# Attention and experts on one core: two projections moved over a stage boundary, a key tile moved in the drain, the last output split

## The chip, the core and the metric

The kernel runs on one core of a Trainium2 chip. The time is device time in microseconds from start to end of one execution. Engines are named as in the profile: PE is TensorE, DVE is VectorE, ACT is ScalarE, POOL is GpSimd, SP is SyncE; SP computes nothing here and issues transfers. DMA issued from POOL is in the queue called software_dynamic, DMA issued from SP in the one called hardware_dynamic.

## What is computed

The input is 8 sequences of 512 tokens with 512 features. Cut to what matters:

```python
xn = layernorm(x)
q, k, v = (split_heads(xn @ W.T) for W in (Wq, Wk, Wv))        # 16 heads of 32
q, k = rope(q), rope(k)
attn = softmax(causal(q @ k.T / sqrt(32)))
attention = merge_heads(attn @ v) @ Wo.T
# experts: 64, each token routed to 4, at most 64 tokens for each
# sequence b has its own batch, all in one layernormed list
routed = scatter_add(w * down(silu(gate(x_e)) * up(x_e)))
shared = (silu(xn @ sh_gate) * (xn @ sh_up)) @ sh_down
out = x + attention + routed + shared
```

Routing is over all 4096 tokens together, so an expert's list is complete only when the last sequence has been routed.

## The kernel before

`build` runs two blocks of code, `stage_one` and `stage_two`. Each is a block with one instruction stream for each engine, and at its end all engines meet in a barrier before the next one begins (line 82 in the traces stands for the stage's context).

**Stage one** goes over the 8 sequences: normalisation, transposition of the normalised rows into `xT` (a high and a low part of each number, so a product is three matmuls, `three_products`, line 50, of 12 matmuls for 4 chunks), the router's logits, the shared expert (PSUM banks `gt`, `up`, `yb`), the ranks of the tokens within the experts (`tp` banks, lines 580 to 590), and the list entries: POOL writes for each sequence 16 indirect transfers into the table `slots` (`list_entry`, line 74). For the last sequence these 16 are issued only in stage two (line 826). SP stores `xT` of every sequence but the last to memory (line 241), loads the four attention weights one by one into `stage` (line 244), and ACT and DVE split them into parts (`wa_hi`, `wa_lo`). `xT` of the last sequence stays where it is, and stage two begins with that sequence.

**The start of stage two.** SP first adds START to each of 40 counters, one instruction each, and NT to `wo_ready` (lines 785 to 787), then loads the `cos` and `sin` tables (788, 789), then the first expert pair's weights, and waits for the 16 list entries to load the table (810 to 812). PE waits for `wo_ready` (1297), makes the first query projection (`project_first`, into bank 0 of `ring`), then for each further tile a projection (`project`, 1270) followed by the transposition of the tile before (`turn`, 1165). DVE rotates each tile in between (`rope`, 1016). Ahead of the seventh rotation DVE waits for the table (1092) and makes the expert rows from it, on which POOL's first gather waits.

**Each sequence** has 4 groups of 4 heads. A group's scores are computed twice (`scores` for the row maxima, `scores_t` for the exponentials), in three fills of the four `ring` banks; ACT exponentiates each fill (`exps`, 925), POOL masks the diagonal (`causal`, 861), PE makes the sums of the weights in `sum_bank` and the weighted values in `o_bank` (`sums` 1238, `values` 1229, both through `heads` 1219, key tiles in the order 0, 1, 3, 2, with the first to start the accumulation and the last to stop it). DVE inverts the sums in two halves (`inverse` 1071), scales (`heads_scaled` 1078), and with ACT splits the result (`heads_out`, `heads_low`). The expert pairs' matmuls are written in between. All orders are written out by hand, the same for every sequence.

**The drain** is what PE does after the last `scores_t` of a sequence (lines 1357 to 1373): the output projection (`output`, 1282) over the first two head groups for token tiles 1, 2 and 3, with the last group's `sums` and `values` between them, then the third group, the first projection of the next sequence, the last group, and the down projection of the next expert pair. `output(1, ...)` needs the `ring` bank that the last exponential reads. The last group's `sums` wait for `o_inv` (both halves of the group before inverted) and for the masked tiles; its `values` wait for `o_ready` (the group before scaled). ACT copies the four finished tiles into `wo_out` (988 to 993): the first after `wo_full`, then a wait for the last tile, then the other three. POOL adds them to the output rows by one accumulating transfer of 1 MB (893), after all four copies and after the scatters of this sequence.

Of the kernel before, what the change touches and what calls it, by code (L numbers as in the profile page):

```python
# [19 lines left out]
ALU = mybir.AluOpType  # L20
ACT = mybir.ActivationFunctionType
# [23 lines left out]
EPS = 1e-5  # L45
KOFF = (0, 512, 1024, 896)
PW = 1280


def three_products(nc, out, left, right, chunks):  # L50
# [8 lines left out]
def build(nc, d):  # L59
    with ExitStack() as whole:  # L60
        def sbw(name, shape, dt=F32):
            return whole.enter_context(nc.sbuf_tensor(name, shape, dt))

        ident = sbw("ident", [P, P])
        xT = [sbw(f"xT_{a}", [P, KC, S], F32R) for a in "hl"]
        w_parts = [sbw(f"w_{'hl'[a]}", [P, 4, KC, H], F32R) for a in range(2)]

        row_u = sbw("row_u", [P, 2, NT * TOPK], U32)
        entry = sbw("entry", [P, 2, NT * TOPK, 2])
        stage_one(nc, d, ident, w_parts, xT, row_u, entry)  # L70
        stage_two(nc, d, ident, w_parts, xT, row_u, entry)


def list_entry(nc, d, row_u, entry, u, k):
# [3 lines left out]
        in_=entry[:, u, k, :], in_offset=None)  # L78


def stage_one(nc, d, ident, w_parts, xT, row_u, entry):
    with ExitStack() as ctx:
        def sb(name, shape, dt=F32):
            return ctx.enter_context(nc.sbuf_tensor(name, shape, dt))
# [11 lines left out]
        def banks(name, n):  # L96
            return [ctx.enter_context(nc.psum_tensor(f"{name}{j}", [P, 512], F32)) for j in range(n)]

        tp, gt, up, yb = banks("tp", 2), banks("gt", 2), banks("up", 2), banks("yb", 2)

        stage = sb("stage", [P, 2, KC * H])
        sg = [sb(f"sg_{a}", [P, KC, I], F32R) for a in "hl"]
# [108 lines left out]
        @block.sync  # L211
        def _(sp):
            def load_x(i, u):
                sp.dma_start(x_in[:, u], xv[bass.ds(2 * i + u, 1)].rearrange("o p t c -> p (o t) c"))\
                    .then_inc(x_loaded[u], 16)

            def store_xn(n):
                sp.wait_ge(xn_ready, START + n + 1)
                sp.dma_start(xnv[bass.ds(n, 1)].rearrange("o p t c -> p (o t) c"), xn[:]).then_inc(xn_stored, 16)

            load_x(0, 0)
            for s in counts:
                sp.sem_inc(s, START)
            for t, name in CONSTS:
                sp.dma_start(t[:], d[name]).then_inc(const_in, 16)
            for n, (src, parts, width) in enumerate(weights):
                if n >= 2:
                    sp.wait_ge(w_hi, n - 1)
                    sp.wait_ge(w_lo, n - 1)
                sp.dma_start(staged(n), src).then_inc(w_loaded[n % 2], 16)  # L230
            load_x(0, 1)
            sp.dma_start(d["out"][T:T + CAP, :], d["zeros"]).then_inc(init_done, 16)
            store_xn(0)
            sp.wait_ge(w_lo, NW)

            def sequence(i, u, after):
                n = 2 * i + u
                if after:
                    sp.wait_ge(xT_lo, START + KC * (n + 1))
                    for a in range(2):  # L240
                        sp.dma_start(d["xT"][n, a].bitcast(F32), xT[a][:].bitcast(F32)).then_inc(xT_stored, 16)
                if u == 0:
                    sp.wait_ge(wa_lo, START + i)
                    sp.dma_start(stage[:, 0].rearrange("p (k n) -> p k n", k=KC),
                                 wTv[bass.ds(i, 1)].rearrange("o p k n -> p (o k) n")).then_inc(wa_loaded, 16)
                if after:
# [50 lines left out]
        def _(act):  # L297
# [16 lines left out]
            def sequence(i, u, after):  # L314
                n = 2 * i + u
                b, full = tp_use(i, u, TP_LOGITS)
                act.wait_ge(tp_full, full)
                act.wait_ge(logits_read, START + n)
                nc.scalar.activation(lg_part[:], b[:].rearrange("p (t e) -> p t e", t=NT)[:, :, E:2 * E],
                                     ACT.Copy).then_inc(lg_part_ready, 1)  # L320
                for c in range(IC):
                    m = IC * u + c
                    act.wait_ge(gu_full, START + 2 * IC * i + m + 1)
                    act.wait_ge(hT_lo, START + 2 * IC * i + max(m - 1, 0))
                    nc.scalar.activation(h[:, m % 2], gt[m % 2][:], ACT.Tanh, scale=0.5).then_inc(tanh_ready, 1)
                    act.wait_ge(h_ready, START + 2 * IC * i + m + 1)
                    if c == 0:
                        act.wait_ge(y_full, START + NT * n)
                    nc.scalar.activation(hT[0][:, c], h[:, m % 2], ACT.Copy).then_inc(hT_hi, 1)
                    if c == 0:  # L330
                        act.wait_ge(ex_in, START + n + 1)
                        nc.scalar.activation(ex[:], ex[:], ACT.Exp).then_inc(ex_ready, 1)
                if after:
                    x_high(i + u, 1 - u)
                if u == 0:

                    act.wait_ge(wa_loaded, START + 16 * (i + 1))
                    nc.scalar.activation(w_parts[0][:, bass.ds(i, 1)].rearrange("p o k n -> p (o k n)"), stage[:, 0],
                                         ACT.Copy).then_inc(wa_hi, 1)
# [4 lines left out]
        def _(dve):  # L344
# [59 lines left out]
            def sequence(i, u, after):  # L404
# [8 lines left out]
                def gate(c):  # L413
                    m = IC * u + c
                    dve.wait_ge(tanh_ready, START + 2 * IC * i + m + 1)
                    hb = h[:, m % 2]
                    link(nc.vector.scalar_tensor_tensor(out=hb, in0=hb, scalar=1.0, in1=gt[m % 2][:],
                                                        op0=ALU.add, op1=ALU.mult))
                    nc.vector.scalar_tensor_tensor(out=hb, in0=hb, scalar=0.5, in1=up[m % 2][:],
                                                   op0=ALU.mult, op1=ALU.mult)\  # L420
                        .then_inc(h_ready, 1)
                    dve.wait_ge(hT_hi, START + 2 * IC * i + m + 1)
# [90 lines left out]
        def _(pe):  # L513
# [16 lines left out]
            def sequence(i, u, after):  # L530
# [13 lines left out]
                for c in range(IC):  # L544
# [1 line left out]
                    pe.wait_ge(w_lo, 3)  # L546
                    pe.wait_ge(h_ready, START + 2 * IC * i + max(m - 1, 0))
                    for w, bank in ((sg, gt), (su, up)):
                        last = three_products(nc, bank[m % 2][:], lambda a, k: w[a][:, k, c * P:(c + 1) * P],
                                              lambda a, k: xT[a][:, k], range(KC))  # L550
                    last.then_inc(gu_full, 1)
                if after:
# [42 lines left out]
def stage_two(nc, d, ident, w_parts, xT, row_u, entry):  # L595
    with ExitStack() as ctx:
        def sb(name, shape, dt=F32):
            return ctx.enter_context(nc.sbuf_tensor(name, shape, dt))
# [1 line left out]
        def sem(name):  # L600
            return ctx.enter_context(nc.semaphore(name))

        counts = []

        def count(name):

            counts.append(sem(name))
            return counts[-1]

        def bank(name):  # L610
            return ctx.enter_context(nc.psum_tensor(name, [P, 512], F32))

        ring = ctx.enter_context(nc.psum_tensor("ring", [P, 4, 512], F32))
        o_bank, sum_bank = bank("o_bank"), bank("sum_bank")
        ea, eb = bank("ea"), bank("eb")

# [165 lines left out]

        @block.sync
        def _(sp):
            for s in counts:
                sp.sem_inc(s, START)
            sp.sem_inc(wo_ready, NT)  # L787
            sp.dma_start(cos[:], d["cos"]).then_inc(const_in, 16)
            sp.dma_start(sin[:], d["sin"]).then_inc(const_in, 16)

# [31 lines left out]
        def _(pool):  # L822
# [18 lines left out]
            def sequence(i, more):  # L841
# [37 lines left out]
                for g in range(NG + 1):  # L879
# [8 lines left out]
                        add_expert(g, 1)  # L888
                    if g < NG and (g + 2 < PAIRS or more):
                        gather(i, g + 2)  # L890
                pool.wait_ge(wo_ready, START + NT * (i + 2))
                pool.wait_ge(added, FIRST + 16 * (ADDS * i + 2 * PAIRS))
                nc.gpsimd.dma_start(ov[B - 1 - i], wo_out[:],
                                    accum_op=ALU.add).then_inc(added, 16)

            all_sequences(sequence, pool)
            pool.wait_ge(added, FIRST + 16 * ADDS * B)

        @block.scalar
        def _(act):  # L900
# [14 lines left out]
            def sequence(i, more):  # L915
# [72 lines left out]
                heads_out(NG - 1)  # L988
                act.wait_ge(wo_full, START + i + 1)
                wo_copy(0)  # L990
                act.wait_ge(*full(i, "wo", NT - 1))
                for t in range(1, NT):
                    wo_copy(t)

            all_sequences(sequence, act)
# [132 lines left out]
        def _(pe):  # L1128
# [29 lines left out]
            def sequence(i, more):  # L1158
# [152 lines left out]
                for g in range(NG + 1):  # L1311
# [117 lines left out]
```

## Time and profile before

| | |
|---|---|
| time, median of 3 runs | 1402.78 us (1401.52 to 1407.05) |
| the profiled execution's own time | 1405.54 us |
| its span, first to last instruction | 1403.5 us |
| mean granted TensorE clock | 0.981 |
| PE busy | 1319.1 us, 94% |
| DVE busy | 853.5 us, 61% |
| ACT, POOL busy | 396.2 us, 389.5 us, 28% each |

A busy share is an average over stages with different limits. The granted clock is the part of TensorE's full speed that was let through: 1.00 is 2.4 GHz, 0.50 is 1.2 GHz. In the rows further down a row of a timeline has the start in us, the duration in us, the engine and line, the operation, the output and inputs, the count of instructions merged, and in brackets the engine's idle time before it and what ended that. For sums and values one matmul of the source stands as two records, so 24 records are three key tiles of four heads.

### The profile page before, as it was taken

The numbers are of one execution on the slowest core, as the hardware profiler recorded it, in microseconds if no ns is written. First come the engines' busy times: TensorE is split into PE (matmuls) and PEld (weight loads), VectorE is DVE, ScalarE is ACT, GpSimd is POOL, SyncE is SP. The second block draws the span as 40 slices with busy tenths as digits, with TensorE's granted clock in tenths as the row PEclk, the third lists the DMA queues.
The fourth block names the chain that finished last, engine by engine and source line by source line (L and its number), as shares of the span: only waits on it lengthen the run. The fifth ranks groups of instructions, "written<-read, shape, count | busy, mean of one in ns | idle before, by whom it ended". The sixth has DMA issues, their size and how long they took to land.

```text
span 1403.5 us, 24586 instructions
## 1 busy us (share of the span) xinstructions
PE 1319.1 (94%) x10472; PEld 847.8 (60%) x10472; DVE 853.5 (61%) x1377; ACT 396.2 (28%) x521; POOL 389.5 (28%) x462
## 2 busy tenths in 40 slices
PE   5999999788999999999999999999999999999985
PEld 4888888664446645754575457545744574467443
DVE  4888788654565665656565646664657375647562
ACT  2222222111341233123323322233233223422431
POOL 0266665541230133013202320231122212311230
PEclk9999999989999999999999999999999999999997
DMA  7454545158674375438445744663477157813612
GB/s 264 150 181 157 205 166 190 36 152 281 240 239 120 120 271 180 135 117 289 151 135 181 236 141 135 225 238 94 139 247 254 55 141 248 291 45 90 232 36 30
DMA packets 141901, 239.91 MB, mean 171 GB/s; under 512 B 21521, under 2 KB 88593, under 8 KB 138177
## 3 DMA queue, kind: packets, MB, share of 16 engines
q1 hardware_dynamic: 123664, 198.05, 40.1%
q0 software_dynamic: 18128, 40.29, 12.1%
q8 instruction: 83, 1.36, 0.4%
q14 instruction: 26, 0.20, 0.0%
HBM read 189.93 MB, written 48.66 MB: 170 GB/s over the span
## 4 chain that ended last, share of the span: by engine, by line
PE 66%; ACT 5%; DVE 5%; POOL 1%; issue 1%; DMA 1%; ACTq 0%; SPq 0%; DVEq 0%; POOLq 0%
PE ring L55 13%; PE ring L1184 6%; PE ring L1199 6%; PE eb L1146 5%; PE ea L1146 5%; ACT prob L930 5%; PE ring L1291 5%; PE eb L1256 5%; PE o_bank L1224 5%; PE sum_bank L1224 5%; PE o_bank L55 3%; DVE peak L1058 3%; PE ring L1170 2%; PE sum_bank L55 2%; PE ring L1203 2%; DVE ring L1053 1%
## 5 line engine op out<-in xcount | busy, mean ns | idle before, releaser
L1053 DVE TENSOR_TENSOR ring<-ring,mask 128x512 f32<-128x512 f32 (+1 forms) x96 | 84.2, 877 | 221.2 <-PE ring L1184 221.2
L930 ACT ACTIVATE prob<-ring 128x2048 f32<-128x2048 f32 (+1 forms) x96 | 152.9, 1593 | 206.7 <-PE ring L1203 206.7
L1058 DVE TENSOR_REDUCE peak<-ring 128x4 f32<-128x2048 f32 (+3 forms) x128 | 187.8, 1488 | 3.3
L866 POOL TENSOR_SCALAR_AFFINE_SELECT prob<-prob 128x512 f32<-128x512 f32 x128 | 79.6, 634 | 355.7 <-ACT prob L930 355.6
L1076 DVE RECIPROCAL t<-sum_bank 128x256 f32<-128x256 f32 x64 | 109.9, 1737 | 98.4 <-PE sum_bank L1224 98.4
L76 POOL DMA_INDIRECT slots<-entry,row_u x128 | 140.7, 1100 | 37.3 <-issue 37.0
L856 POOL DMA_INDIRECT out_rows<-ye,now_s x64 | 92.7, 1448 | 103.1 <-DMA out_rows<-ye,now_s 93.9
L1146 PE MATMUL ea<-wgu,xeT 128*64 128x384 f32 x512 | 107.2, 497 | 0.7 <-ACT xeT L903 0.7
L1146 PE MATMUL eb<-wgu,xeT 128*64 128x384 f32 x512 | 105.9, 492 | 0.0
L1028 DVE TENSOR_TENSOR t<-ring,cos 128x512 f32<-128x512 f32 x64 | 44.2, 691 | 90.4 <-PE ring L55 83.7
L1256 PE MATMUL eb<-wdn,heT 128*64 128x512 f32 x384 | 92.9, 620 | 0.6 <-ACT heT L912 0.6
L1224 PE MATMUL sum_bank<-prob,ones 128*32 128x512 f32 (+3 forms) x1024 | 90.4, 454 | 0.0
L921 ACT ACTIVATE turned_h<-ring 128x512 fp32r<-128x512 f32 x64 | 38.3, 599 | 184.2 <-PE ring L1170 184.2
L1224 PE MATMUL o_bank<-prob,v 128*32 128x512 f32 (+3 forms) x1024 | 82.3, 439 | 1.5 <-issue 1.5
L55 PE MATMUL ring<-w_h,xT_h 128*128 128x512 f32 x144 | 60.7, 422 | 7.8 <-SPq L787 7.8
L1184 PE MATMUL ring<-turned_h 32*128 32x128 f32 (+3 forms) x512 | 50.4, 382 | 18.0 <-ACT prob L930 14.0
L849 POOL COPY now_s<-row_s 64x2 uint32<-64x2 uint32 x32 | 5.8, 180 | 208.9 <-ACT ye L940 208.9
L1184 PEld LDWEIGHTS ring<-turned_h 32*128 32x128 f32 x512 | 24.6, 182 | 64.4 <-ACT prob L930 44.4
L1199 PEld LDWEIGHTS ring<-turned_h 32*128 32x128 f32 x512 | 24.8, 182 | 58.8 <-DVE peak L1058 41.8
L55 PE MATMUL ring<-w_h,xo_h 128*128 128x512 f32 x144 | 59.4, 413 | 0.0
L1199 PE MATMUL ring<-turned_h 32*128 32x128 f32 (+3 forms) x512 | 50.7, 384 | 8.7 <-DVE peak L1058 5.4
L55 PE MATMUL ring<-w_h,xT_l 128*128 128x512 f32 x144 | 57.9, 402 | 0.0
(213 smaller groups left out, 2798.8 us busy)
## 6 DMA issues: line engine op xcount, KB each, us to landing
wgu<-in_w_gate SPq DMA_DIRECT2D x128, 384.0 KB, 4.4
wgu<-in_w_up SPq DMA_DIRECT2D x128, 384.0 KB, 5.9
wdn<-in_w_down SPq DMA_DIRECT2D x64, 768.0 KB, 6.0
x_in<-in_x SPq DMA_DIRECT2D x8, 1024.0 KB, 6.7
xn_rows<-xn SPq DMA_DIRECT2D x8, 1024.0 KB
out_rows<-y_out SPq DMA_DIRECT2D x32, 256.0 KB, 2.1
out_rows<-prob POOLq DMA_DIRECT2D x8, 1024.0 KB, 13.8
xT_rows<-xT_h SPq DMA_DIRECT2D x7, 1024.0 KB, 9.4
```

The costliest lines, as they stand in the source:

```text
L55: last = nc.tensor.matmul(out, left(a, c), right(b, c), start=(m == 0), stop=(m == len(terms) - 1))
L76: return nc.gpsimd.indirect_dma_start(out=d["slots"], out_offset=bass.IndirectOffsetOnAxis(ap=row_u[:, u, k:k + 1], axis=0), in_=entry[:, ...
L856: nc.gpsimd.indirect_dma_start(out=d["out"], out_offset=bass.IndirectOffsetOnAxis(ap=now_s[:, ab:ab + 1], axis=0), in_=ye[ab * CAP:(ab + 1 ...
L930: nc.scalar.activation(prob[:, :, to:to + width], ring[:, :, 0:width], ACT.Exp, scale=SCALE)\
L1053: nc.vector.tensor_tensor(diagonal, diagonal, mask[:, 0:own * P].unsqueeze(1).to_broadcast([P, GH, own * P]), ALU.add)\
L1058: nc.vector.tensor_reduce(peak[:, t], ring[:, :, col:col + width], AX_X, ALU.max)\
L1076: nc.vector.reciprocal(t1[:, part], sum_bank[:, part]).then_inc(o_inv, 1)
L1146: last = nc.tensor.matmul((ea, eb)[w][ab * CAP:(ab + 1) * CAP, 0:I], xeT[:, k, ab * CAP:(ab + 1) * CAP], wgu[:, w, ab, k], start=(k == 0), ...
L1184: last = nc.tensor.matmul(b[:, col:col + width], turned[a][d, 0, g, t * P:(t + 1) * P], turned[c][d, 1, g, 0:width], start=(a + c == 0), s ...
L1199: nc.tensor.matmul(b[:, col:col + width], turned[a][d, 1, g, t * P:(t + 1) * P], turned[c][d, 0, g, S - width:S], start=(a + c == 0), stop ...
L1224: last = nc.tensor.matmul(out[h * HD:(h + 1) * HD, t * P:S], left(t, h), prob[:, h, KOFF[t]:KOFF[t] + S - t * P], start=(t == 0), stop=(t ...
L1256: last = nc.tensor.matmul(eb[ab * CAP:(ab + 1) * CAP, :], heT[:, c, ab * CAP:(ab + 1) * CAP], wdn[:, ab, c], start=(c == 0), stop=(c == IC ...
```

## The change

It has four parts. The PSUM banks `gt` and `up` of stage one become the four banks of `ring`, which now lives through both stages. The counters of stage two are made in `build`, and SP sets them in stage one, behind its wait for the shared weights (after line 234), so SP's instructions at the start of stage two go. PE makes the query projections of tiles 0 and 1 of the first sequence at the end of its stage one, after a wait for the query weights; in stage two it only raises the two counters. In the drain, the last group's `sums` and `values` of key tile 0 come ahead of `output(1, ...)`. In all sequences ACT waits for each output tile by itself, and in the last one POOL adds each tile by a transfer of its own; the wait for the scatters comes first.

```diff
+COUNTS = ("ring_full", "rope_read", "qk_ready", "v_ready", "turn_hi", "turn_ready", "first_full",
...
+          "heT_full", "heT_ready", "ye_full", "ye_ready", "now_set")
...
+        ring = whole.enter_context(nc.psum_tensor("ring", [P, 4, 512], F32))
+        early = whole.enter_context(nc.semaphore("early"))
+        two = {name: whole.enter_context(nc.semaphore(name)) for name in COUNTS}
+        stage_one(nc, d, ident, w_parts, xT, row_u, entry, ring, early, two)
+        stage_two(nc, d, ident, w_parts, xT, row_u, entry, ring, early, two)
...
-        tp, gt, up, yb = banks("tp", 2), banks("gt", 2), banks("up", 2), banks("yb", 2)
+        tp, yb = banks("tp", 2), banks("yb", 2)
+        gt, up = [ring[:, j] for j in range(2)], [ring[:, 2 + j] for j in range(2)]
...
             sp.wait_ge(w_lo, NW)
+            for s in two.values():
+                sp.sem_inc(s, START)
+            sp.sem_inc(two["wo_ready"], NT)
...
             both(sequence, pe)
+            pe.wait_ge(wa_lo, START + 1)
+            for t in range(2):
+                three_products(nc, ring[:, t], lambda a, k: xT[a][:, k, t * P:(t + 1) * P],
+                               lambda a, k: w_parts[a][:, 0, k], range(KC)).then_inc(early, 1)
...
         @block.sync
         def _(sp):
-            for s in counts:
-                sp.sem_inc(s, START)
-            sp.sem_inc(wo_ready, NT)
             sp.dma_start(cos[:], d["cos"]).then_inc(const_in, 16)
...
-                pool.wait_ge(wo_ready, START + NT * (i + 2))
                 pool.wait_ge(added, FIRST + 16 * (ADDS * i + 2 * PAIRS))
-                nc.gpsimd.dma_start(ov[B - 1 - i], wo_out[:],
-                                    accum_op=ALU.add).then_inc(added, 16)
+                if more:
+                    pool.wait_ge(wo_ready, START + NT * (i + 2))
+                    nc.gpsimd.dma_start(ov[B - 1 - i], wo_out[:], accum_op=ALU.add).then_inc(added, 16)
+                else:
+                    for t in range(NT):
+                        pool.wait_ge(wo_ready, START + NT * (i + 1) + t + 1)
+                        nc.gpsimd.dma_start(ov[B - 1 - i, :, t], wo_out[:, t], accum_op=ALU.add).then_inc(added, 16)
...
                 wo_copy(0)
-                act.wait_ge(*full(i, "wo", NT - 1))
                 for t in range(1, NT):
+                    act.wait_ge(*full(i, "wo", t))
                     wo_copy(t)
...
                 if is_first(i):
-                    pe.wait_ge(wo_ready, START + NT)
-                    project_first(0)
+                    pe.wait_ge(early, 2)
+                    pe.sem_inc(first_full, 1)
+                    pe.sem_inc(ring_full, 1)
                 for n in range(1, len(TILES)):
-                    project(*TILES[n])
+                    if i or n > 1:
+                        project(*TILES[n])
                     turn(n - 1)
...
+                sums(NG - 1, (0,))
+                values(NG - 1, (0,))
                 output(1, range(2))
-                sums(NG - 1, (0, 1, 3))
-                values(NG - 1, (0, 1, 3))
+                sums(NG - 1, (1, 3))
+                values(NG - 1, (1, 3))
                 output(2, range(2))
```

## Rows read from the trace of the kernel before

**Rows 1.** The page's chain of waits that ended last: shares of the span by engine.

```profile
PE 66%; ACT 5%; DVE 5%; POOL 1%; issue 1%; DMA 1%; ACTq 0%; SPq 0%; DVEq 0%; POOLq 0%
```

**Rows 2.** PE's waits over the whole run: in total us, times, longest us.

```profile
PE ring L1291 <- ACT prob L930: 9.0, 8, 1.1
...
PE ring L55 <- SPq L787: 7.8, 1, 7.8
...
PE ring L1170 <- DVE prob L1035: 3.1, 1, 3.1
```

**Rows 3.** Timeline of the first drain, all engines.

```profile
414.95 3.37 DVE L1076 RECIPROCAL t<-sum_bank 128x256 f32<-128x256 f32 x2 [4.92 <-PE sum_bank L1224]
...
418.62 0.29 PE L1203 MATMUL ring<-shift_rows,ones_r 32*128 32x256 f32 x4
...
420.04 0.50 PE L1291 MATMUL ring<-w_h,xT_h 128*128 128x512 f32 x1 [1.12 <-ACT prob L930]
...
421.07 0.39 PE L1291 MATMUL ring<-w_l,xT_h 128*128 128x512 f32 x1
421.30 0.39 PE L1291 MATMUL ring<-w_h,xT_l 128*128 128x512 f32 x1
421.62 1.93 PE L1224 MATMUL sum_bank<-prob,ones 128*32 128x512 f32 x24
```

**Rows 4.** Stretches of 10 us from each drain's stall: PE busy (instructions), granted clock, DMA.

```profile
418.90:428.90 10.00, 8.88 (x84) 1.00 0.00 0
...
1370.40:1380.40 10.00, 8.88 (x72) 0.83 0.01 2
```

**Rows 5.** PE's timeline in the third sequence, around another stall.

```profile
623.04 0.45 PE L1184 MATMUL ring<-turned_h 32*128 32x384 f32 x4 [1.51 <-ACT prob L930]
...
624.05 4.49 PE L1256 MATMUL eb<-wdn,heT 128*64 128x512 f32 x12
```

**Rows 6.** The chain of waits at the boundary: start us, us, what.

```profile
300.94 2.15 DMA slots<-entry,row_u
...
303.51 6.42 DMA table_s<-slots
...
312.36 0.63 PE ring L1170 x4
```

**Rows 7.** Timeline of the boundary, all engines.

```profile
274.34 0.27 PE L589 MATMUL tp<-before_b,ones_b 128*128 128x256 bf16 x1
...
279.34 0.19 DVE L503 CAST before_b<-before 128x64 bf16<-128x64 f32 x1
280.04 0.10 POOL L823 MEMSET pool_zero<- 128x2 f32 x1 [9.24 <-POOLq L82]
...
282.45 0.34 SPq L788 DMA_DIRECT2D cos<-in_cos  x1
...
289.85 0.60 PE L1170 MATMUL ring<-ident,prob 128*128 128x128 f32 x4
```

**Rows 8.** Timeline of stage one, SP's queue, and ACT's first use after its stores.

```profile
24.11 0.33 SPq L241 DMA_DIRECT2D xT_rows<-xT_h  x1
...
47.57 1.07 ACT L306 ACTIVATE xT_h<-tp 128x512 fp32r<-128x512 f32 x2
```

**Rows 9.** Timeline of the end: ACT's copies and the last transfer's issue.

```profile
1387.15 0.60 ACT L951 ACTIVATE prob<-eb 128x512 f32<-128x512 f32 x1 [1.78 <-PE eb L1291]
...
1389.25 1.57 ACT L951 ACTIVATE prob<-ring 128x512 f32<-128x512 f32 x3 [1.50 <-PE ring L1291]
1391.12 1.41 POOL L893 DMA_DIRECT2D out_rows<-prob  x1 [18.95 <-ACT prob L951]
```

**Rows 10.** DMA issues (KB each, median us from issue to landing): last 19 us, then whole run.

```profile
out_rows<-prob POOLq DMA_DIRECT2D x1, 1024.0 KB, 9.9
...
out_rows<-ye,now_s POOLq DMA_INDIRECT x64, 5.2
```

**Rows 11.** Stretches of 2 us at the end: POOL busy, granted clock, DMA share, GB/s.

```profile
1394.00:1396.00 2.00, 0.00 (x0) 0.50 1.12 117
```

More of the change, by code:

```diff
@@ L47 @@
 PW = 1280
+COUNTS = ("ring_full", "rope_read", "qk_ready", "v_ready", "turn_hi", "turn_ready", "first_full",
+          "v_full", "wo_full", "masked_s", "s_read", "shift_hi", "shift_lo", "shift_full",
+          "shift_in", "exp_done", "masked", "pv_done", "sum_done", "o_inv", "o_ready",
+          "o_hi", "o_lo", "wo_ready", "gu_in0", "gu_in1", "gu_in2", "gu_in3",
+          "dn_in", "xeT_full", "xeT_ready", "gu_full2", "tanh_ready2", "gated", "he_ready",
+          "heT_full", "heT_ready", "ye_full", "ye_ready", "now_set")
 def three_products(nc, out, left, right, chunks):
@@ L69, in build @@
         entry = sbw("entry", [P, 2, NT * TOPK, 2])
-        stage_one(nc, d, ident, w_parts, xT, row_u, entry)
-        stage_two(nc, d, ident, w_parts, xT, row_u, entry)
+        ring = whole.enter_context(nc.psum_tensor("ring", [P, 4, 512], F32))
[3 more added lines that the diff above has]
+        stage_two(nc, d, ident, w_parts, xT, row_u, entry, ring, early, two)
 def list_entry(nc, d, row_u, entry, u, k):
@@ L78, in list_entry, with stage_one @@
         in_=entry[:, u, k, :], in_offset=None)
-def stage_one(nc, d, ident, w_parts, xT, row_u, entry):
+def stage_one(nc, d, ident, w_parts, xT, row_u, entry, ring, early, two):
     with ExitStack() as ctx:
@@ L324, in sequence @@
                     act.wait_ge(hT_lo, START + 2 * IC * i + max(m - 1, 0))
-                    nc.scalar.activation(h[:, m % 2], gt[m % 2][:], ACT.Tanh, scale=0.5).then_inc(tanh_ready, 1)
+                    nc.scalar.activation(h[:, m % 2], gt[m % 2], ACT.Tanh, scale=0.5).then_inc(tanh_ready, 1)
                     act.wait_ge(h_ready, START + 2 * IC * i + m + 1)
@@ L416, in gate @@
                     hb = h[:, m % 2]
-                    link(nc.vector.scalar_tensor_tensor(out=hb, in0=hb, scalar=1.0, in1=gt[m % 2][:],
+                    link(nc.vector.scalar_tensor_tensor(out=hb, in0=hb, scalar=1.0, in1=gt[m % 2],
                                                         op0=ALU.add, op1=ALU.mult))
-                    nc.vector.scalar_tensor_tensor(out=hb, in0=hb, scalar=0.5, in1=up[m % 2][:],
+                    nc.vector.scalar_tensor_tensor(out=hb, in0=hb, scalar=0.5, in1=up[m % 2],
                                                    op0=ALU.mult, op1=ALU.mult)\
@@ L548, in sequence @@
                     for w, bank in ((sg, gt), (su, up)):
-                        last = three_products(nc, bank[m % 2][:], lambda a, k: w[a][:, k, c * P:(c + 1) * P],
+                        last = three_products(nc, bank[m % 2], lambda a, k: w[a][:, k, c * P:(c + 1) * P],
                                               lambda a, k: xT[a][:, k], range(KC))
@@ L592, in _, with stage_two @@
             both(sequence, pe)
-def stage_two(nc, d, ident, w_parts, xT, row_u, entry):
+            pe.wait_ge(wa_lo, START + 1)
+            for t in range(2):
+                three_products(nc, ring[:, t], lambda a, k: xT[a][:, k, t * P:(t + 1) * P],
+                               lambda a, k: w_parts[a][:, 0, k], range(KC)).then_inc(early, 1)
+def stage_two(nc, d, ident, w_parts, xT, row_u, entry, ring, early, two):
     with ExitStack() as ctx:
@@ L601, in sem @@
             return ctx.enter_context(nc.semaphore(name))
-        counts = []
         def count(name):
-            counts.append(sem(name))
-            return counts[-1]
+            return two[name]
         def bank(name):
             return ctx.enter_context(nc.psum_tensor(name, [P, 512], F32))
-        ring = ctx.enter_context(nc.psum_tensor("ring", [P, 4, 512], F32))
         o_bank, sum_bank = bank("o_bank"), bank("sum_bank")
@@ L890, in sequence @@
                         gather(i, g + 2)
-                pool.wait_ge(wo_ready, START + NT * (i + 2))
                 pool.wait_ge(added, FIRST + 16 * (ADDS * i + 2 * PAIRS))
-                nc.gpsimd.dma_start(ov[B - 1 - i], wo_out[:],
-                                    accum_op=ALU.add).then_inc(added, 16)
+                if more:
[5 more added lines that the diff above has]
+                        nc.gpsimd.dma_start(ov[B - 1 - i, :, t], wo_out[:, t], accum_op=ALU.add).then_inc(added, 16)
             all_sequences(sequence, pool)
-            pool.wait_ge(added, FIRST + 16 * ADDS * B)
+            pool.wait_ge(added, FIRST + 16 * (ADDS * B + NT - 1))
         @block.scalar
```

## The prediction

> **What bounds the kernel now.** I read the chain of waits first: PE carries two thirds of it and no other engine over 5% [rows 1], so time comes out only where PE stands still, runs at half clock, or has finished. PE's own waits come next [rows 2]. Three concern this change: 9.0 us in eight waits of at most 1.1 in front of the output projections, released by the last exponential; 7.8 us once at the start of stage two, released by SP's counters; 3.1 us once in front of a transposition. Then I read the place of each, one drain [rows 3], the eight drains' clock [rows 4], the boundary [rows 6, 7] and the end [rows 9 to 11].
>
> **The drain.** PE ends the last scores at 418.91 and starts the output projection at 420.04, 1.12 us idle, because the exponential still reads the bank [rows 3]. The change puts key tile 0's sums and values into this gap. They need nothing that is late: both halves of the reciprocal end at 414.95 + 3.37 = 418.32, 0.6 us before PE is free [rows 3]. Key tile 0 is half of the columns of the 24 records that take 1.93 us, so its sums take some 0.9 us and its values as much: more than the gap. Behind them the bank is free, and the masks of the other tiles have 2 us more. So all eight waits go, 9.0 us. Against it stand two more changes between full-width and narrow matmuls in each drain: the first sums begin 0.32 us after the last output matmul where those are 0.23 apart [rows 3], so 0.09 each, 8 x 0.18 = 1.4. Net 7.6 us, with 9.0 and 6.0 (double price) as ends. What follows in the drain is PE's own work or shifts with it: DVE's reciprocal, scaling and split begin when the sums end, as before.
>
> **The clock in the drain.** Eight stretches of 10 us from the stall on have the same work, 8.88 us busy. The granted clock is 1.00 in the first three drains and 0.83 in the last five; the first and the last stand in [rows 4]. 10 x 0.17 = 1.7 us each, 8.5 us in all, from a part at 1.2 GHz that begins behind the gap. What decides is not shown: the first three have the same gap. A longer wait, 1.51 us in front of scores, comes once in each sequence, and only in the third is it followed by slow matmuls, 12 in 4.49 us, 0.37 apiece [rows 5]. That is one in eight where a gap remains; with the gap filled I leave one in the eight drains, so four of five go: 6.8 us. The ends: all five go, 8.5; all eight drains slow, a loss of 5.1.
>
> **The boundary.** PE ends its last matmul of stage one at 274.34 + 0.27 = 274.61; DVE ends last at 279.53 and POOL's first instruction follows 0.5 us later, at 280.04 [rows 7]. Two projections of 12 matmuls at 0.23 are 5.5 us: PE now ends at about 280.3, after DVE, and the barrier moves by some 0.7 us. The ends: 0 if the barrier does not wait for the last matmuls; 5 if all 24 ran at half clock. No gain is possible here, since DVE still comes at 279.53. What starts at the barrier is POOL's chain: 16 list entries, the last at 300.94, landing after 2.15; the table's load, issued at 303.51, 6.42 us; then DVE's cast, the rotation behind it, and PE's transposition at 312.36 [rows 6]. The change shortens none of it. PE saves two projections and the wait for the counters, 282.4 to 289.85 [rows 2, 7]. But the tables for the rotation must still come, so I place its first transposition near 285.3, and it only waits longer at the seventh tile: the 3.1 us grow to 7 or so. So the 7.8 us of the counters are worth nothing, and the boundary costs 0.7. The restart at half clock behind the longer wait (nearest row 1.7 [rows 4]) is there before too, after the 3.1; between 0 and 1.7 more I take 0.
>
> SP's 41 counter instructions took at most 282.45 - 280.04 = 2.4 us [rows 7]. In stage one they delay the stores of xT, now at 24.11. ACT overwrites that buffer at 47.57 [rows 8]; with 9.9 us for a transfer of 1 MB [rows 10] the store lands by 37 and hides. The loads of query weights queued behind it and of the first experts (1.7 us earlier) have longer. POOL passes nothing new. ACT's waits per tile finish three copies 1 us earlier; in seven sequences nobody waits for that, as PE's waits name no such copy, so 0.
>
> **The end.** ACT copies tile 0 at 1387.15 to 1387.75 but POOL issues the one transfer at 1391.12, after three more copies; it lands 9.9 later, at 1401.0 [rows 9, 10], and 2.5 us of program follow. The engines are full meanwhile, share 1.12 [rows 11], so I take the data's time, from the end of the issue at 1392.53 to 1401.0, 8.5 us, as work that four transfers share. A quarter's issue costs between 0.35 (a quarter of 1.41) and 1.41; I take 0.6. With the 0.3 us from copy to issue, the first is issued from 1388.05 to 1388.65, and 8.5 later all has landed: 1397.15, a gain of 3.8. PE's last tile is then no limit: its copy ends by 1389.9. The ends: 5.8 if only the last quarter counts, issued by 1391.4 and landing as a scatter does, 5.2 - 1.4 = 3.8 later [rows 10]; a loss of 7.8 if each quarter waited for the one before, 4 x 5.2 = 20.8 us from 1388.05.
>
> The Trainium skill speaks against this part: "DMA: Bandwidth & Descriptors", Bandwidth, wants transfers batched to 1 MiB, and its anatomy section puts a fixed 2.0 us on each. By three more of these in a row, 6.0 us, the end would come 2.2 later and not 3.8 earlier. The row of the scatter bears out a fixed share, but each scatter waits for the one before, and these four do not.
>
> **The sum**, against the profiled execution's own 1405.54: 7.6 + 6.8 + 3.8 - 0.7 = 17.5, so 1388.0. That execution stands 2.76 above the median of the three; subtracting from the median gives 1385.3. If part of the surplus is slow stretches, as the spread of 5.5 us over three runs allows, the change takes away what the median has less of. I put it between, at 1387.0.
>
> **The rivals.**
> 1. The clock does not follow the gap. For it: three drains with the same gap at full clock. Then the drops stay, and the time is 1387.0 + 6.8 = 1393.8; with all eight drains slow 1399. The Trainium skill, "TensorE: Matmul & The Clock Gate", Part 1, says the number of slow matmuls varies between runs of one kernel and warns against fitting it; by that the 6.8 is nothing to count on, and the three fast drains agree. 20%.
> 2. The boundary pays. If the table came as early as PE, the first transposition's 4.5 us would reach the end, and no 0.7: 1381.8. Against it: PE already waits 3.1 for the table's chain. 7%.
> 3. The four transfers run in a row. Then the end loses 7.8 instead of gaining 3.8: 1398.6. For it only the scatter row, against it the full engines. 5%.
> 4. The part in the drain does not do what it says: the wait returns behind key tile 0, in front of the output or the next sums, and the drops stay. 3.8 - 0.7 remain: 1399.7. Against it 2 us of margin. 6%.
> 5. Slower: PE's sums now stand in front of the output in PE's order and wait for DVE's reciprocal. With x us of lateness beyond the 0.6 margin, each drain loses x. To be 7 us slower against the 10.7 that the rest still brings (7.6 + 3.8 - 0.7) takes 17.7 / 8 = 2.2 us, so a reciprocal 2.8 later than in [rows 3]; at 3.5 later the time is 1402.8 - 10.7 + 8 x 2.9 = 1415. Nothing in the rows is that late. 4%.
>
> **The numbers.** The forecast has 58%. No less than 0.5%, 7.0 us, can be told from no change. The forecast with its own bounds covers 1381 to 1392; the range goes on to rival 1 and stops at 1396, leaving out the far ends of rivals 1, 3, 4 and 5. Under 1395.8 lie the forecast, rival 2 and most of rival 1: 84%. Rivals 3 and 4 and the rest of 1 lie within 0.5%: 12%. Slower: 4%.
>
> **What would show it.** In the changed profile: no wait in front of the first output projection behind the scores, sums of key tile 0 starting within 0.1 us of the scores' end, PE's total wait there near 0; granted clock 1.00 in nearly all drain stretches. At the boundary POOL's first instruction about 0.7 later, the table landing about 0.7 later, and PE's wait in front of the seventh transposition near 7 us. At the end, four issues from about 1.5 us after the first copy starts, and the last landing about 9.4 after that start. The forecast is wrong if drains stay at 0.83, if a wait stands behind key tile 0, or if the last quarter lands more than 12 us after the first copy.

## The result, and the profile after

The changed kernel takes 1389.06 us (median of four runs, 1386.83 to 1391.31) against 1404.91 us (four runs, 1401.52 to 1408.09) of the kernel before on the same chip: ratio 0.9888 with an interval of 0.9856 to 0.9919, 15.9 us less. The two profiled executions have 1405.54 and 1388.94 us, 16.6 us apart where the sum had 17.5.

**The waits.** From PE's list of waits after the change (total us, times, longest):

```profile
PE ring L1183 <- DVE prob L1048: 11.2, 2, 6.3
```

The two rows of 9.0 and 7.8 us in [rows 2] are gone. The 3.1 us there have become 11.2 in two waits, 4.87 and 6.33, both at the boundary.

**A drain.** The first drain on PE's timeline (start, duration, line, output and inputs, count):

```profile
419.58 0.28 PE L1216 MATMUL ring<-shift_rows,ones_r 32*128 32x256 f32 x4
419.79 1.06 PE L1237 MATMUL sum_bank<-prob,ones 128*32 128x512 f32 x8
420.67 1.04 PE L1237 MATMUL o_bank<-prob,v 128*32 128x512 f32 x8
421.65 0.50 PE L1304 MATMUL ring<-w_h,xT_h 128*128 128x512 f32 x1
```

Sums start with the scores' end, and no bracket of idle time stands behind a row: the gap of 1.12 us in [rows 3] is filled. The same in stretches of 10 us from the scores' end, first and eighth drain (PE busy, the other engines, granted clock, DMA):

```profile
419.80:429.80 10.00, 10.00 (x89) 5.58 (x86) 3.36 (x4) 1.55 (x2) 1.20 (x2) 1.00 0.01 2
...
1359.00:1369.00 10.00, 10.00 (x89) 5.53 (x86) 3.15 (x4) 1.54 (x2) 1.22 (x2) 1.00 0.01 2
```

PE is busy for all of it and the clock stays at 1.00 in all eight, against 8.88 busy and 0.83 in five of eight [rows 4]. From the end of the scores to the end of the last output matmul each drain now needs:

| drain | 1 | 2 | 3 | 4 | 5 | 6 | 7 | 8 |
|---|---|---|---|---|---|---|---|---|
| before, us | 18.82 | 18.88 | 18.82 | 20.46 | 20.41 | 20.43 | 20.42 | 18.82 |
| after, us | 17.78 | 17.84 | 17.79 | 17.84 | 17.78 | 17.87 | 17.78 | 16.21 |

(The eighth has no projection of a next sequence.) The three undisturbed drains give 1.03 each, the five others 2.6: 16.17 us in all.

**The clock elsewhere.** Two stretches at half clock are new, both behind the wait of 1.5 us in front of scores, which is longer than the drain's gap and not touched by the change:

```profile
353.53 0.65 PE L1197 MATMUL ring<-turned_h 32*128 32x384 f32 x4 [1.51 <-ACT prob L943]
...
355.29 3.64 PE L1269 MATMUL eb<-wdn,heT 128*64 128x512 f32 x12
...
1158.05 0.45 PE L1197 MATMUL ring<-turned_h 32*128 32x384 f32 x4 [1.51 <-ACT prob L943]
...
1159.06 4.49 PE L1269 MATMUL eb<-wdn,heT 128*64 128x512 f32 x12
```

It is the picture of [rows 5], which showed it in the third sequence alone. After the change it stands in the first, third and seventh. The profiled executions of the eleven kernels below have it in none to two sequences (in one with the drain's part alone), so it is not shown that the change brings the two more; they may belong to this execution.

**The boundary.** Timeline of all engines, rows that answer to [rows 7]:

```profile
278.95 0.20 DVE L516 CAST before_b<-before 128x64 bf16<-128x64 f32 x1
279.31 0.39 PE L61 MATMUL ring<-w_h,xT_l 128*128 128x512 f32 x1
279.98 0.10 POOL L832 MEMSET pool_zero<- 128x2 f32 x1 [9.54 <-POOLq L91]
279.99 0.34 SPq L797 DMA_DIRECT2D cos<-in_cos  x1
...
284.56 1.09 PE L1183 MATMUL ring<-ident,prob 128*128 128x128 f32 x4 [4.87 <-DVE prob L1048]
...
312.24 1.09 PE L1183 MATMUL ring<-ident,prob 128*128 128x128 f32 x4 [6.33 <-DVE prob L1048]
```

and the chain of waits there, which answers to [rows 6]:

```profile
303.42 6.40 DMA table_s<-slots
```

The cosine table is asked for as soon as POOL begins, without the counters' 2.4 us; PE's first transposition comes 5.3 us earlier than in [rows 7]. Yet the seventh comes at 312.24 against 312.36, since the table lands no earlier. POOL begins 0.83 us after DVE's end where it was 0.51: PE's early projections now end last, at 279.70, 0.55 us after DVE, and hold the barrier up by some 0.3 us.

**The end.** ACT's copies and POOL's issues, then their DMA row (KB each, median us to landing), then stretches of 1 us while data move (the four last columns: POOL busy, granted clock, DMA share, GB/s):

```profile
1373.25 0.60 ACT L964 ACTIVATE prob<-eb 128x512 f32<-128x512 f32 x1 [1.78 <-PE eb L1304]
1373.95 1.99 ACT L964 ACTIVATE prob<-ring 128x512 f32<-128x512 f32 x3
1374.39 3.67 POOL L907 DMA_DIRECT2D out_rows<-prob  x4 [13.52 <-ACT prob L964]
```

```profile
out_rows<-prob POOLq DMA_DIRECT2D x4, 256.0 KB, 6.6
```

```profile
1375.00:1376.00 1.00, 0.31 (x2) 0.00 (x0) 0.00 (x0) 0.84 (x2) 1.00 (x3) 1.00 0.40 16
1376.00:1377.00 1.00, 0.00 (x0) 0.00 (x0) 0.00 (x0) 0.00 (x0) 1.00 (x3) 1.00 0.76 100
...
1383.00:1384.00 1.00, 0.00 (x0) 0.00 (x0) 0.00 (x0) 0.00 (x0) 0.00 (x0) 0.50 0.32 57
```

POOL issues beside ACT's copies, one transfer every 0.92 us (3.67 / 4). The last of the four by itself, its issue and its time to landing:

```profile
1376.23 1.83 POOL L907 DMA_DIRECT2D out_rows<-prob  x1
```

```profile
out_rows<-prob POOLq DMA_DIRECT2D x1, 256.0 KB, 8.0
```

So it lands at about 1384.2 (the issues overlap, which is why this one's row is longer than 0.92). From the end of the last output matmul to the end of the span there were 14.29 us (1389.21 to 1403.5); now there are 11.60 (1375.30 to 1386.9).

**The account**, from the two profiled executions: drains -16.17; two stretches at half clock elsewhere +1.10 and +1.31 (the first is the step in PE's lead over the kernel before at 353.5, from 0.15 ahead, 353.53 against 353.68, to 0.95 behind at the end of the first drain's scores, 419.86 against 418.91; the second is what the way from the first to the eighth drain lost beside the drains, 13.56 - 12.25); boundary -0.15; end -2.69. Sum -16.60.

### The profile page after: what moved, and what is told of

It reads as the page before. It is cut to its first block, busy times and chain, and to the rows that moved or that the text cites. A ratio compares the mean times of both kernels' runs of the same rounds, so it can differ in the third digit from the quotient of the medians.

```text
span 1386.9 us, 24590 instructions
## 1 busy us (share of the span) xinstructions
PE 1314.7 (95%) x10472; PEld 845.9 (61%) x10472; DVE 853.4 (62%) x1377; ACT 398.2 (29%) x521; POOL 393.3 (28%) x465
## 4 chain that ended last, share of the span: by engine, by line
PE 67%; ACT 5%; DVE 4%; POOL 1%; issue 1%; DMA 1%; SPq 0%; DVEq 0%; POOLq 0%
PE ring L61 13%; PE ring L1197 6%; PE ring L1212 6%; PE eb L1159 6%; PE eb L1269 6%; PE ea L1159 5%; PE o_bank L1237 5%; PE ring L1304 5%; ACT prob L943 5%; PE sum_bank L1237 4%; PE o_bank L61 3%; DVE peak L1071 2%; PE ring L1183 2%; PE sum_bank L61 2%; PE ring L1216 2%; PE sum_bank L1228 1%
## 5 line engine op out<-in xcount | busy, mean ns | idle before, releaser
L1159 PEld LDWEIGHTS eb<-wgu,xeT 128*64 128x64 f32 x512 | 34.0, 136 | 38.8 <-issue 34.7
```

Of the source, the lines that this page charges most:

```text
L1159: last = nc.tensor.matmul((ea, eb)[w][ab * CAP:(ab + 1) * CAP, 0:I], xeT[:, k, ab * CAP:(ab + 1) * CAP], wgu[:, w, ab, k], start=(k == 0), ...
```

## The experiments

**One part alone, three kernels.** Each is the kernel before with one part of the change: the drain's order; the early projections and counters with the shared `ring`; the four last transfers with ACT's waits.

```diff
+                sums(NG - 1, (0,))
+                values(NG - 1, (0,))
                 output(1, range(2))
-                sums(NG - 1, (0, 1, 3))
-                values(NG - 1, (0, 1, 3))
+                sums(NG - 1, (1, 3))
+                values(NG - 1, (1, 3))
```

> Only key tile 0 is moved in the drain, the rest is the kernel before. Theory (the gap of 1.1 us costs its own length and the slow stretch behind it): no wait of PE in front of the output projection behind the last scores, scores' end to the last output matmul 17.8 us in all drains where it was 18.8 or 20.4, granted clock 1.00 in all eight drains, time 12 to 16 us under the kernel before. Rival (the clock does not follow the gap): the drains take 17.8 or 19.4 us, about five of eight below 1.00, time 8 us under the kernel before.

> Only the two projections at the end of stage one and the counters set there, the rest is the kernel before. Theory (the table's chain sets the boundary): PE's first transposition of stage two some 5 us earlier, PE's wait in front of the seventh 6 us where it was 3.1, the table landing within 0.8 us of before, the first drain not earlier than before, time within 2 us of the kernel before. Rival (PE's chain sets it): the first drain and the time 4 to 5 us earlier.

> Only the four transfers of the last output and ACT's waits for each tile, the rest is the kernel before. Theory (data time shared by four, issued one after the other): from the last output matmul to the end 11.6 us where it was 14.3, so 2.7 less, and nothing else changes. Rival (the copies' new order helps every sequence): more than 4 us less, the drains of the other sequences shorter. Rival (the transfers run in a row): the end is 5 us or more later.

| part | time, us | ratio to before | us by the ratio |
|---|---|---|---|
| drain alone | 1391.36 | 0.9903 (0.9881 to 0.9924) | -13.6 |
| boundary alone | 1407.78 | 1.0007 (0.9989 to 1.0024) | +1.0 |
| end alone | 1402.22 | 0.9981 (0.9969 to 0.9994) | -2.7 |

They add up to -15.3, the whole change to -15.7 by its ratio: the parts do not help or hurt one another beyond the measurement. With the drain alone the eight drains take 17.77 to 17.88 us (16.22 the last), all at 1.00:

```profile
419.00:429.00 10.00, 10.00 (x86) 5.54 (x87) 3.37 (x4) 1.54 (x2) 1.10 (x2) 1.00 0.01 2
```

With the end alone the drains stay as they were, five of eight slow. With the boundary alone six of eight are.

**Does the gap draw the stretch at half clock?** First, the changed kernel with the gap put back: PE waits for the last exponential ahead of key tile 0.

```diff
+                pe.wait_ge(exp_done, START + FILLS * NG * (i + 1))
                 sums(NG - 1, (0,))
                 values(NG - 1, (0,))
```

> The changed kernel, and ahead of the sums of key tile 0 PE waits for the last exponential, so that the gap of about 1.1 us is back with the new order behind it. Theory (the gap draws the slow stretches): the waits cost 8 to 9 us and in several drains (3 to 8 of eight) the granted clock is under 1.00 again, 1.7 us each: 13 to 20 us over the changed kernel. Rival (the new order of the matmuls keeps the clock up, or the slow stretches fall where they like): all drains but one or two at 1.00, 8 to 10 us over the changed kernel.

1397.65 us (1397.15 to 1400.19, six runs; ratio 0.9951, 0.9933 to 0.9969), 8.6 over the changed kernel, where eight gaps of 1.12 us are 9.0: no cost beyond the idle time. The gap stands in all eight drains, and all eight stay at 1.00. The first on PE's timeline, and its stretch of 10 us:

```profile
421.96 1.06 PE L1237 MATMUL sum_bank<-prob,ones 128*32 128x512 f32 x8 [1.13 <-ACT prob L943]
```

```profile
420.90:430.90 10.00, 8.94 (x81) 4.69 (x82) 2.16 (x3) 1.53 (x2) 1.06 (x2) 1.00 0.00 0
```

So the theory that the gap alone brings the clock down fell. Next the other way round, the kernel before, in its own order, with four matmuls that compute nothing of use in the gap (nothing is left out).

```diff
+                pe.wait_ge(shift_in, START + NG * (i + 1))
+                pe.wait_ge(o_inv, START + 2 * (NG * (i + 1) - 1))
+                for m in range(4):
+                    nc.tensor.matmul(sum_bank[:], w_parts[0][:, 3, 0, 0:P], w_parts[0][:, 3, 1], start=True, stop=True)
                 output(1, range(2))
```

> The kernel before, its order kept, with four wide matmuls of no use into the sums' bank in the drain's gap, as long as the gap. After e4 two theories stand. Theory A (the gap is needed for the slow stretch, though it is not enough): granted clock 1.00 in nearly all drains, the wait in front of the output under 0.2 us, time 6 to 9 us under the kernel before, as the fill costs what the wait did. Theory B (what stands behind the gap decides, wide output matmuls there draw the slow stretch, narrow ones keep it off): several of eight drains still at 0.83, time within 3 us of the kernel before.

1398.52 us (1395.51 to 1403.46, ten runs; ratio 0.9953, 0.9937 to 0.9968): 6.6 less by the ratio with no work moved or saved. Each drain takes what an undisturbed one took before, 18.85 to 18.88 us, and all eight are at 1.00. The gap's row, where the idle time was:

```profile
419.19 1.21 PE L1360 MATMUL sum_bank<-w_h 128*128 128x512 f32 x4
```

So in the old order the drain's drop needs the gap; the run before showed that a gap alone does not suffice. Each such count of drains is from one profiled execution. The ten runs with the gap filled spread from 1395.51 us at a mean granted clock of 0.989 to 1403.46 at 0.982, so the time at half clock differs from run to run. What lies behind the gap differs: output matmuls in the kernel before [rows 3], key tile 0's sums and values with the gap put back. To test that, the changed kernel with the gap and behind it eight matmuls of the output's shape that compute nothing of use:

```diff
+                pe.wait_ge(exp_done, START + FILLS * NG * (i + 1))
+                pe.wait_ge(shift_in, START + NG * (i + 1))
+                pe.wait_ge(o_inv, START + 2 * (NG * (i + 1) - 1))
+                for m in range(8):
+                    nc.tensor.matmul(sum_bank[:], w_parts[0][:, 3, 0, 0:P], w_parts[0][:, 3, 1], start=True, stop=True)
                 sums(NG - 1, (0,))
```

> The changed kernel, in each drain with the wait for the last exponential put back ahead of key tile 0's sums and values (the 1.1 us gap), and with eight useless matmuls of 128 by 128 by 512 (about 1.9 us) put between the gap and those sums, so that behind the gap come wide matmuls as in the kernel before. Theory (a slow stretch needs the gap with wide matmuls right behind it): some of the eight drains, about five, show a granted clock under 1.00 and cost 1.7 us more each; the time is about 8 x (1.1 + 1.9) = 24 us over the changed kernel's, and 30 or more with the slow stretches. Rival (the new order in itself, or where the other slow stretches fall, decides): all eight drains at 1.00 and the time about 24 us over.

1418.82 us (1415.85 to 1421.31, four runs), 29.8 over the changed kernel. In the profiled execution six drains stay at 1.00 and two, the fifth and the eighth, fall to 0.83 (first, fifth and eighth drain):

```profile
421.00:431.00 10.00, 9.34 (x76) 5.12 (x80) 0.69 (x1) 1.13 (x2) 0.67 (x2) 1.00 0.00 0
968.00:978.00 10.00, 8.87 (x66) 4.32 (x62) 0.92 (x2) 1.54 (x2) 1.15 (x2) 0.83 0.01 2
1382.00:1392.00 10.00, 9.23 (x64) 4.89 (x64) 0.69 (x1) 1.24 (x2) 0.77 (x2) 0.83 0.00 0
```

That is fewer than the five expected, but in the expected direction: two of eight with matmuls of the output's shape behind the gap, none of eight with sums and values. The profiled execution was the fastest of the four (mean granted clock 0.986); the others took 1.8 to 5.5 us more at 0.985 to 0.981, so at least two of them spent more time at half clock, and no trace shows where. The eight matmuls also make each drain 2 us longer than the gap alone does (21.00 against 18.98 in the first), so what follows the gap and when the next gap comes changed together. The run does not settle what decides in which drains the clock falls.

**Where the boundary's gain went.** Both kernels with eight of the last sequence's sixteen list entries left out, so that the table comes earlier; the experts then lack half of that sequence's tokens.

```diff
-            sp.wait_ge(lists_done, 16 * NT * TOPK)
+            sp.wait_ge(lists_done, 16 * 8)
...
-            for k in range(NT * TOPK):
+            for k in range(8):
```

> The kernel before with 8 of the last sequence's 16 list entries left out, so half of its routed tokens do not reach their experts; it measures the table's chain. Theory (that chain sets the boundary): the table lands 10 us earlier, PE's 3.1 us wait in front of the seventh transposition is gone, the first drain 3 to 5 us earlier. Rival (PE's own chain sets it): the first drain within 1 us of before.

> The changed kernel with the same 8 of 16 list entries left out. Theory (the table's chain hides what the early projections and counters save): the table lands 10 us earlier, PE's 6.3 us wait is gone, the first drain 6 to 8 us earlier than in the changed kernel, and 3 to 5 us earlier than in the kernel before with the same entries left out. Rival (the projections moved are worth nothing by themselves): no more than 3 to 5 us earlier, as in that one.

With the short list the kernel before takes 1401.22 us (ratio 0.998, 0.9967 to 0.9993), 2.8 less by the ratio; its 3.1 us wait is gone. The changed kernel takes 1379.82 (ratio 0.9826, 0.9802 to 0.985), by the ratios 8.7 less than with the whole list. Of its two boundary waits one is left, that for the rotation:

```profile
PE ring L1183 <- DVE prob L1048: 5.3, 1, 5.3
```

The first drain's scores end at 410.42 against 414.45 in the kernel before, both with the short list: 4.0 us. Not all of it is the early projections'. Stage two itself begins 1.6 us earlier, at POOL's first instruction (before, then changed, both with the short list):

```profile
282.46 0.10 POOL L823 MEMSET pool_zero<- 128x2 f32 x1 [9.20 <-POOLq L82]
```

```profile
280.90 0.10 POOL L832 MEMSET pool_zero<- 128x2 f32 x1 [9.58 <-POOLq L91]
```

That execution of the kernel before had two stretches in stage one at a granted clock of 0.83 (88 to 98 and 183 to 193 us), where the changed kernel's had 1.00. Counted from POOL's first instruction the gain is 2.5 us (129.52 against 131.99). With the whole list the two kernels were 0.15 apart before the stretch at 353.5. So the early projections do bring time, and the table's chain hides it.

**Can the chain be started earlier?** The changed kernel with two of the sixteen entries issued by POOL ahead of the barrier and the mask's load moved behind the rest.

```diff
+            pool.wait_ge(entry_ready, START + B)
+            nc.gpsimd.tensor_tensor(pool_idle[:, 3:4], neg_half[:, 0:1], neg_half[:, 1:2], ALU.add)
+            for k in range(2):
+                list_entry(nc, d, row_u, entry, 1, k).then_inc(lists_done, 16)
...
-            for k in range(NT * TOPK):
+            for k in range(2, NT * TOPK):
```

> The changed kernel with the first two list entries of the last sequence issued by GpSimd ahead of the barrier between the stages, the other fourteen behind it, the mask's load last; the same work in all. Theory (the table's chain of GpSimd's list entries is what hides the boundary part of the change): two entries are about 2.5 us of that chain, so the last row of the table, the seventh transposition of key tile 0's probabilities and the end of the first drain's scores all come about 2.5 us earlier, TensorE's 6.3 us wait falls to about 3.5, and the time is 2 to 3.5 us under the changed kernel's, near 1386.5. Rival: the two entries ahead of the barrier hold GpSimd and the barrier up by as much as they save, the 6.3 us wait shrinks but the first drain's scores end within 0.5 us of where they ended, and the time is within 1 us of the changed kernel's.

1388.19 us (1386.91 to 1390.03, four runs; ratio 0.9883, 0.9865 to 0.9901): not distinguishable from the changed kernel. The theory missed and its rival holds. Timeline of the boundary:

```profile
279.52 0.98 POOL L86 DMA_INDIRECT slots<-entry,row_u  x1 [0.45 <-issue]
...
280.81 0.97 POOL L86 DMA_INDIRECT slots<-entry,row_u  x1 [0.30 <-issue]
283.96 0.34 SPq L801 DMA_DIRECT2D cos<-in_cos  x1
...
303.69 2.50 SPq L825 DMA_DIRECT2D table_s<-slots  x1
```

POOL reaches the barrier at 281.78 and stage two starts 2.2 us later, at 283.96, where it was 279.99. That is 4 us lost, 0.6 of them already at DVE's end (279.74 against 279.15), for 2.6 us of entries, so the table is asked for at 303.69 against 303.42. The seventh wait falls from 6.3 to 2.7 us only because PE itself is later.

**How many transfers at the end.** The changed kernel with two transfers of 512 KB, and the same with the two early entries.

```diff
-                    for t in range(NT):
-                        pool.wait_ge(wo_ready, START + NT * (i + 1) + t + 1)
-                        nc.gpsimd.dma_start(ov[B - 1 - i, :, t], wo_out[:, t], accum_op=ALU.add).then_inc(added, 16)
+                    for t in range(0, NT, 2):
+                        pool.wait_ge(wo_ready, START + NT * (i + 1) + t + 2)
+                        nc.gpsimd.dma_start(ov[B - 1 - i, :, t:t + 2], wo_out[:, t:t + 2], accum_op=ALU.add).then_inc(added, 16)
```

> The changed kernel with the last output in two transfers of two tiles each. Theory (POOL's issues, 0.9 us apart, feed the engines too slowly at first, and the data time of 7.5 to 8 us does the rest): from the last output matmul to the end within 0.7 us of the 11.6 of four transfers. Rival (each transfer has a fixed cost in a row): 2 us shorter than with four. Rival (the early start is all): 1.5 us longer.

> The kernel with the two early list entries, and the last output in two transfers of 512 KB in place of four of 256 KB. If both stand by themselves, the time is that of the kernel with the early entries less about 0.6 us (the one look at two transfers had 11.0 us from the last output matmul to the end of the span, the changed kernel 11.6): near 1386. If the two transfers are no better than four, the two kernels are within 0.5 us of each other and the distance from the last output matmul to the end of the span is 11.6 or more.

1390.56 us in one run, and 1390.13 (1387.78 to 1391.54, five runs; ratio 0.9894, 0.9877 to 0.991). The hoped-for 1386 of the two together did not come. From the end of the last output matmul to the end of the span: one transfer 14.29 us; four 11.60, 11.35 (end alone) and 10.55 (early entries); two 11.0 and 10.6. POOL's row with two:

```profile
1377.28 2.58 POOL L907 DMA_DIRECT2D out_rows<-prob  x2 [14.22 <-ACT prob L964]
```

Two transfers begin 1.85 us after the first copy starts (1375.43 in that run) instead of 1.14 and end as early. Runs of the same four transfers differ by 1.05 us, more than four and two do. No version here beats the changed kernel.

## Why the prediction came near, step by step

The forecast was 1387.0 us, its own bounds 1381 to 1392 and the range up to 1396; 1389.06 lies in it, and the gain by profiled executions is 16.6 against 17.5. That the sum is so near is in part luck: by the terms below two came out better than predicted (0.6 and 0.85) and two worse (1.2 and 1.1). The terms:

- **Drain, waits.** 7.6 predicted. All eight waits went as worked out, with the reciprocal as far ahead as before (it ends at 419.27, the scores at 419.86). An undisturbed drain gains 1.03 of its 1.12 us: the two switches cost 0.09 together, half of the 0.18 taken, so 8.2 us.
- **Drain, clock.** 6.8 predicted, four of five stretches. All five went, 8.0 us (16.17 - 8.2), but two others behind the waits in front of scores took 2.4 back: 5.6 net. The step said that a filled gap leaves almost no stretch behind it; that is borne out in both orders, by the drain alone and by the filled gap. The one stretch that it allowed for was meant for the drains and none stands there; that the net still lies near 6.8 is chance. It did not foresee that the gap alone would not suffice: with the gap put back the new order kept the clock.
- **Clock, rival 1.** It did not come about in the drains; elsewhere two stretches turned up that no edit explains. The Trainium skill, "TensorE: Matmul & The Clock Gate", Part 1 (on cycling through PSUM banks), says that in another kernel PE's short idle times between groups of matmuls made the clock swing. The traces agree for the old order, 20 of 32 drains in four kernels with the gap (before, boundary alone, end alone, short list) and 0 of 8 with it filled. They do not for the new one with the gap alone put back, 0 of 8; with useless wide matmuls behind the gap it is 2 of 8.
- **Boundary.** A loss of 0.7 predicted. Relative to DVE's end the barrier moved by 0.3, and PE stood 0.15 us better at 353.5: nothing. The mechanism was right, first transposition 284.56 (285.3 predicted), seventh wait 6.3 (7), and the two short lists show that the gain is hidden and not absent.
- **End.** 3.8 predicted, 2.7 measured; this term was mis-sized. The step that failed is the price of an issue, and with it the 8.5 us from the end of the first issue, taken as work that four transfers share. An issue takes 0.92 us and not 0.6, and starts 0.54 after the copy's end instead of 0.3, so the first is out 2.06 us after the copy's start and not 1.5. From there to the last landing pass 8.9 us and not 8.5; in the first two stretches shown above the engines' share is only 0.40 and 0.76. The 8.5 us of one transfer were not all data either: it landed at 1401.0, but from 1400 to 1401 the engines' share was 0.14. The 9.4 us from the first copy's start to the last landing, named among the marks, did not agree with the term (1.5 + 8.5 = 10.0); 11.0 were measured.
- **End, the other price.** The Trainium skill, "DMA: Bandwidth & Descriptors", Bandwidth, wants transfers batched to 1 MiB. That speaks of throughput, and here the start counts: one transfer of 1 MB needs 14.29 us, four of a quarter 10.55 to 11.60, two of a half 10.6 to 11.0. The rival of four transfers in a row is out: they overlap.
- **From the sum to the time.** I went 1 us under the sum because the profiled execution stood 2.76 above the median of three, 1402.78. With a fourth run that median is 1404.91, and the sum itself, 1388.0, was nearer. The same two footings are mixed among the rivals: the fourth is reckoned from 1402.8, the first three from 1387.0, and from there it would stand at 1387.0 + 7.6 + 6.8 = 1401.4.

## What to carry to other kernels

Look at what stands behind each short wait of PE as well as at the wait: here 8.2 us of waits came with some 8 us of half clock, both went when independent work was moved into the gap, and in the profiled execution stretches at half clock elsewhere took 2.4 us back. When a step is moved ahead of a barrier, find the longest chain that starts at the barrier first. PE's saved 5 us were worth nothing while the table's chain stood, about 2.5 us once it was short, and work of that chain put ahead of the barrier only held the barrier up. Split a last transfer so that it starts beside the copies, and count each issue at its own price, 0.92 us here.

## What was not expected of the hardware

A gap of 1.13 us cost little more than itself where sums and values followed it (the first drain takes 18.98 us with it, 17.78 without); with output matmuls behind it, half clock came in 20 of 32 drains of the old order, and with useless matmuls of that shape in 2 of 8 of the new. Which drains it meets is open; whether the new order helps by what follows the gap or by where the gap falls in time is not settled either. An accumulating transfer of 256 KB takes POOL 0.92 us to issue and one of 512 KB 1.29, against 1.41 for 1 MB [rows 9]: the price is mostly by transfer. After POOL's last indirect transfer ahead of a barrier 2.2 us passed before the next stage began, where 0.8 passed after DVE's last instruction; what POOL did in them no row shows.
